# Adding the residual with accumulating DMAs instead of a load and a GpSimd add, in an eight-core attention-and-gate kernel

## Chip, cores and metric

The kernel runs on all 8 cores of one Trainium2 chip. Each core works on its own two sequences of 2048 tokens and no data passes between cores. The metric is device time in microseconds of the slowest core; lower is better.

## What is computed

The input x has shape 16 x 2048 x 1024, float32. The reference, cut to what matters:

```python
xn = layernorm(x)                                  # over the last axis
q, k, v = xn @ Wq.T, xn @ Wk.T, xn @ Wv.T          # 16 heads of 64
s = sliding_window_attention(q, k, v, 128) @ Wo.T  # each query sees itself and 127 keys before it
ql = clip(round(xn / lhs_scale), -127, 127)        # int8 levels, one scale per row of xn
qr = clip(round(rhs / rhs_scale), -127, 127)       # one scale per column of rhs
g = silu((ql @ qr) * lhs_scale * rhs_scale)
return x + s * g
```

The last line is what the change touches: the product s * g and the sum with x.

## The kernel before

A core's 4096 rows are cut into 32 chunks of 128 rows (`NC = 32`, counted by `c`). A row lies on a partition, so a chunk of x is one 128 x 1024 float32 tile of 512 KB. The program is written out by hand per engine; every engine works through its own list in order, and semaphores join the lists.

TensorE's list (`pe_order`) goes through one slot per chunk, and each slot has four gaps. In gap b stand the scores S(c, b) of four heads and the product with the values A(c, b-1), and then groups of projections: Q and K of the next pair of chunks, V of chunk c+2, the quantized matmul F of chunk c-2 and the output projection O of chunk c-2 (`LAG = 2`). In the last two slots (c = 30 and 31) Q, K and V are gone, and a gap holds one F or O group alone. Behind slot 31 stand F and O of chunks 30 and 31 (`last_groups`).

Around a chunk's end the steps are these. F goes through VectorE (`zev`, L388), a tanh on ScalarE (`th`, L579) and VectorE again (`gate`, L395), which leaves silu in `gg`. `t1` (L402, VectorE) multiplies a half (h = 0 or 1) of O in PSUM by `gg` and writes the half of `tt`. `add` (L823, GpSimd) adds the residual: it reads `tt` and the chunk of x that lies in one of three buffers `xr0` to `xr2` and writes the sum over it. `store` (L243, on SyncE's queue) then writes the 512 KB to y. The chunk of x in `xr` has been loaded by `load_xr` (L218), a second load of x: the first (`load_x`, L211, buffers `xs`) feeds the normalization and is overwritten there. For the last chunk, half 1 is added on VectorE (`add_last`, L410), and the two halves are stored apart (`store_last`, L249). GpSimd also computes 1/sqrt(variance) of chunk c+4 (`rstd`, L806 to L816) in each slot, and at the start it issues the weight loads (L839), which are its only DMAs.

The mask of the scores (`msk`, L367) is a VectorE multiply of two tiles in SBUF; A(c, b) waits for it.

SyncE's queue is in order. In the round of slot c it holds: the transpose of the attention output of chunk c-1 (`t_ao`, L238), the store of chunk c-3, the load of x of chunk c+5 (L211), the two transposes of chunk c+4 (`t_xn` L226, `t_ql` L232), and `load_xr` of chunk c-1. What stands behind the store waits until the store's own wait is over. Names such as xr, xs, zz and gg are SBUF tiles, pj, psc and pav are PSUM banks.

Of the kernel before, what the change touches and what calls it, by code (L numbers as in the profile page):

```python
# [10 lines left out]
ALU = mybir.AluOpType  # L11
# [3 lines left out]
NC = 32  # L15
# [3 lines left out]
XS, XR, QLR, VR, NSM, LAG = 4, 3, 7, 6, 8, 2  # L19
# [89 lines left out]
def build():  # L109
    nc = bass.Bass("TRN2", target_bir_lowering=False)  # L110
    dram = lambda n, shp, dt, k="ExternalInput": nc.dram_tensor(n, shp, dt, kind=k).ap()
    x_h = dram("x", [NC * 128, D], F32)
# [11 lines left out]
    bank, before = {}, {}  # L124
# [6 lines left out]
    with ExitStack() as es:  # L131
# [4 lines left out]
        xr = [sb(f"xr{i}", 1024, F32) for i in range(XR)]  # L136
# [8 lines left out]
        ao = [sb(f"ao{i}", 1024, BF16) for i in range(2)]  # L145
        aot = [sb(f"aot{i}", 1024, BF16) for i in range(2)]
        zb, tb = sb("zz", 1024, F32), sb("tt", 1024, F32)
        zz, tt = [[t[:, h * 512:(h + 1) * 512] for h in range(2)] for t in (zb, tb)]
        gg = [sb(f"gg{i}", 1024, F32) for i in range(2)]
        rsb = sb("rsb", 1024, F32)  # L150
        mask = sb("mask_s", 256, BF16)
# [9 lines left out]
        banks = [p[:] for p in pj + pav] + [psc[:, 0:512], psc[:, 512:1024]]  # L161

        names = ["t", "a", "v", "p", "lm", "li", "lb", "stl"]
        names += [f"w{w}{k}" for w in "qkvo" for k in range(8)]
        names += [f"lx{i}" for i in range(XS)] + [f"lr{i}" for i in range(XR)] + [f"st{i}" for i in range(XR)]
        names += [f"{n}{i}" for n in ("txn", "tql", "tao") for i in range(2)]
        names += [f"rh{i}" for i in range(8)]
        S = {n: es.enter_context(nc.semaphore("s_" + n)) for n in names}
# [5 lines left out]
        def op(fn, sem=None, tag=None, n=1):  # L174
            if tok[0].emit:
                i = fn()
                if sem is not None:
                    i.then_inc(S[sem], n)
            if sem is not None:
                tok[0].add(sem, n, tag)  # L180

        def need(eng, sem, tag):
            if tok[0].emit:
                eng.wait_ge(S[sem], tok[0].named[(sem, tag)])

        def landed(eng, sem, nth):
            if tok[0].emit:
                eng.wait_ge(S[sem], 16 * (nth + 1))

        def own(eng, sem):  # L190
            if tok[0].emit:
                eng.wait_ge(S[sem], tok[0].count[sem])
# [5 lines left out]
        def view(t, off, *dims):  # L198
            return bass.AP(t, off, [[t.shape[1], 128]] + [list(d) for d in dims])
# [8 lines left out]
        def load_x(sync, c):  # L208
            if c >= XS:
                need(sync, "v", ("ql", c - XS))  # L210
            op(lambda: sync.dma_start(xs[c % XS][:], x_h[c * 128:(c + 1) * 128, :]), f"lx{c % XS}", c, 16)  # L211

        def load_xr(sync, c):
            if c >= XR:
                landed(sync, f"st{c % XR}", c // XR - 1)
            else:
                need(sync, "t", ("TR", 7, 1))
            op(lambda: sync.dma_start(xr[c % XR][:], x_h[c * 128:(c + 1) * 128, :]), f"lr{c % XR}", c, 16)  # L218

        def t_xn(sync, c):  # L220
            need(sync, "v", ("xn", c))
            sp = c // 2 - 2
            need(sync, "t", ("V", 2 * sp + 1, 1))
            need(sync, "t", ("K", sp, 3))
            o = view(xnt[(c // 2) % 2], (c % 2) * 128, (256, 8), (1, 128))
            op(lambda: sync.dma_start_transpose(o, view(xnr[c % 2], 0, (128, 8), (1, 128))), f"txn{c % 2}", c, 16)  # L226

        def t_ql(sync, c):
            need(sync, "v", ("ql", c))
            if c >= QLR:  # L230
                need(sync, "t", ("F", c - QLR, 1))
            op(lambda: sync.dma_start_transpose(view(qlt[c % QLR], 0, (128, 8), (1, 128)),  # L232
                                                view(qlr[c % 2], 0, (128, 8), (1, 128))), f"tql{c % 2}", c, 16)

        def t_ao(sync, c):
            need(sync, "v", ("norm", c, 3))
            need(sync, "t", ("O", c - 2, 1) if c >= 2 else ("TR", 1 - c, 1))
            op(lambda: sync.dma_start_transpose(view(aot[c % 2], 0, (128, 8), (1, 128)),  # L238
                                                view(ao[c % 2], 0, (128, 8), (1, 128))), f"tao{c % 2}", c, 16)

        def store(sync, c):
            need(sync, "p", ("add", c, 1))
            op(lambda: sync.dma_start(y_h[c * 128:(c + 1) * 128, :], xr[c % XR][:]), f"st{c % XR}", c, 16)  # L243

        def store_last(sync):
            c = NC - 1
            for h, sem in enumerate((f"st{c % XR}", "stl")):
                need(sync, "pv"[h], ("add", c, h))
                op(lambda h=h: sync.dma_start(y_h[c * 128:(c + 1) * 128, h * 512:(h + 1) * 512],  # L249
                                              xr[c % XR][:, h * 512:(h + 1) * 512]), sem, c, 16)  # L250

        def load_rh(sync, i):
            if i == 7:
                need(sync, "p", ("rcast", 0))
            op(lambda: sync.dma_start(stage[i], rhst_h[i * 128:(i + 1) * 128, :]), f"rh{i}", 0, 16)

        def emit_sync(sync):
            for c in range(4):
                load_x(sync, c)
            landed(sync, "wk5", 0)  # L260
            load_x(sync, 4)
            load_x(sync, 5)
            landed(sync, "wv6", 0)
            for i in range(4):
                load_rh(sync, i)
            load_x(sync, 6)
            for i in range(4, 8):
                load_rh(sync, i)
            load_x(sync, 7)
            t_ao(sync, 0)  # L270
            t_ao(sync, 1)
            t_xn(sync, 6)
            for c in range(3):
                load_xr(sync, c)
            load_x(sync, 8)
            t_xn(sync, 7)
            t_ql(sync, 6)
            t_ql(sync, 7)
            t_ao(sync, 2)
            for c in range(4, NC):  # L280
                t_ao(sync, c - 1)
                if c == 4:
                    store(sync, 0)
                store(sync, c - 3)
                if c < NC - 5:
                    load_x(sync, c + 5)
                if c < NC - 4:
                    t_xn(sync, c + 4)
                    t_ql(sync, c + 4)
                load_xr(sync, c - 1)  # L290
            t_ao(sync, NC - 1)
            for c in (NC - 3, NC - 2):
                if c == NC - 2:
                    load_xr(sync, NC - 1)
                store(sync, c)
            store_last(sync)
            for i in range(XR):
                landed(sync, f"st{i}", (NC - 1 - i) // XR)
            landed(sync, "stl", 0)
# [97 lines left out]
        def t1(v, c, h):  # L397
            need(v, "t", ("O", c, h))
            need(v, "v", ("g", c, h))
            if c:  # L400
                need(v, "p", ("add", c - 1, h))
            op(lambda: v.tensor_tensor(tt[h], banks[bank["O", c, h]], gg[c % 2][:, h * 512:(h + 1) * 512],  # L402
                                       ALU.mult), "v", ("ev", "O", c, h))

        def add_last(v):
            c = NC - 1
            landed(v, f"lr{c % XR}", c // XR)
            own(v, "v")
            r = xr[c % XR][:, 512:1024]
            op(lambda: v.tensor_tensor(r, tt[1], r, ALU.add), "v", ("add", c, 1))  # L410

        def rabs(v, i):
            landed(v, f"rh{i}", 0)
# [21 lines left out]
        def evac_v(v, g):  # L435
            k, i, h = g
            if k in ("Q", "K"):
                need(v, "t", g)
                dst = (qt if k == "Q" else kt)[i % 2]
                op(lambda: v.tensor_copy(dst[:, h * 512:(h + 1) * 512], banks[bank[g]]), "v", ("ev",) + g)  # L440
            elif k == "F":
                zev(v, i, h)
            elif k == "O":
                t1(v, i, h)
            elif evacuator(g) == "v":
                ev_t(v, g)

        def emit_vector(v):
# [87 lines left out]
            for c in range(NC - LAG, NC):  # L536
                for h in range(2):
                    t1(v, c, h)
            add_last(v)


# [274 lines left out]
            op(lambda: p.tensor_tensor(f(RSTD), f(YT), f(Y0), ALU.mult), "p", ("rstd", c))  # L816

        def add(p, c, h):
            need(p, "v", ("ev", "O", c, h))
            if h == 0:  # L820
                landed(p, f"lr{c % XR}", c // XR)
            r = xr[c % XR][:, h * 512:(h + 1) * 512]
            op(lambda: p.tensor_tensor(r, tt[h], r, ALU.add), "p", ("add", c, h))  # L823

        def rq_p(p, i):
            need(p, "v", ("rsc", i - i % 2))
# [15 lines left out]
        def emit_gpsimd(p):  # L842
# [34 lines left out]
            for g in last_groups()[2 * LAG:-1]:  # L877
                add(p, *g[1:])

        programs = [emit_sync, emit_vector, emit_scalar, emit_tensor, emit_gpsimd]  # L880
        for f in programs:
            f(None)
        tok[0] = Tokens(tok[0].named)

        @block.sync
        def _(sync):
            emit_sync(sync)
# [42 lines left out]
```

## Time and profile before

| | us |
|---|---|
| median of 3 runs | 697.18 (696.71 to 697.42) |
| span of the profiled execution, slowest core (core 7) | 698.4 |
| spans of all 8 cores | 693.8 to 698.4 |
| TensorE busy, core 7 | 668.7 (96%) |
| VectorE busy | 477.0 (68%) |
| ScalarE busy | 344.8 (49%) |
| GpSimd busy | 177.8 (25%) |

The page gives one execution of the slowest core, and its span runs from the first to the last instruction. Busy shares are averages over stages with different limits. The chain that ended last is followed back from the last instruction, at each step to what released it. A wait at the end of the program, for a store to land, is part of the span. The profiled execution's span is 1.2 us above the median of the timed runs; nothing else of it is given, so sums are made on the span and their difference is carried to the median.

### The profile page before, as it was taken

To read this page: it belongs to the slowest core of one execution; us is meant where nothing else is said; L and a number is where in the kernel's file an instruction comes from. 1 tells how busy PE (TensorE), PEld (TensorE's weight loads), DVE (VectorE), ACT (ScalarE), POOL (GpSimd) and SP (SyncE) were. 2 spreads that over 40 slices of the span, in tenths; PEclk is the share of its full clock that TensorE was granted. 3 is DMA by queue.
4 is the path that set the end of the run, shared out by engine and by line. 5 is a ranking of instruction groups with operands and counts; after the bars stand their busy time and mean duration, and the time that the engine had idled before them with its cause. 6 is when DMAs were issued, how large, how long until landed. Compare 5 with 4: busy or idle time off the path is not lost.

```text
span 698.4 us, 17033 instructions; the slowest of 8 cores (693.8 to 698.4 us)
## 1 busy us (share of the span) xinstructions
PE 668.7 (96%) x5756; PEld 414.4 (59%) x5756; DVE 477.0 (68%) x936; ACT 344.8 (49%) x475; POOL 177.8 (25%) x295
## 2 busy tenths in 40 slices
PE   2899999899999999999999999999999999999987
PEld 1784465556665566666655666666556666665543
DVE  4636566767777776777777677777777677755595
ACT  2424776355544545555445455554454555534441
POOL 4601480122222212222222122122221222211122
PEclk9989899999999999999999999999999999999999
DMA  8998187265466555556554555546564654452144
GB/s 195 157 195 247 63 123 179 57 150 116 121 137 117 114 113 112 118 122 127 136 122 107 116 112 118 125 121 139 118 110 101 125 114 118 103 122 66 53 111 137
DMA packets 108948, 86.21 MB, mean 123 GB/s; under 512 B 91072, under 2 KB 91328, under 8 KB 108864
## 3 DMA queue, kind: packets, MB, share of 16 engines
q1 hardware_dynamic: 103824, 76.56, 48.1%
q0 software_dynamic: 4608, 8.39, 7.9%
q8 instruction: 49, 0.80, 0.5%
q14 instruction: 35, 0.29, 0.2%
q10 hardware_dynamic: 432, 0.16, 0.1%
HBM read 54.69 MB, written 16.78 MB: 102 GB/s over the span
## 4 chain that ended last, share of the span: by engine, by line
PE 88%; DVE 5%; issue 3%; POOL 1%; ACT 1%; DMA 1%; DVEq 0%; POOLq 0%; ACTq 0%
PE pj L670 43%; PE pj L661 29%; PE psc L754 5%; PE pav L782 4%; PE pav L784 2%; PE pav L661 1%; PE psc L661 1%; DVE sm L305 1%; DVE ee L367 1%; PE pj L655 1%; DVE sm L337 1%; PE psc L743 1%; DMA xs<-x 1%; ACT ee L573 1%; DVE sm L414 0%
## 5 line engine op out<-in xcount | busy, mean ns | idle before, releaser
L823 POOL TENSOR_TENSOR xr<-tt,xr 128x512 f32<-128x512 f32 x63 | 79.7, 1266 | 381.3 <-DVE sm L376 320.5
L573 ACT ACTIVATE ee<-psc 128x1024 bf16<-128x1024 f32 (+1 forms) x128 | 128.3, 1002 | 96.1 <-PE psc L754 95.7
L670 PE MATMUL pj<-qrhs,qlt 128*128 128x512 bf16 x512 | 120.5, 379 | 0.0
L670 PE MATMUL pj<-wo,aot 128*128 128x512 bf16 x512 | 120.0, 379 | 0.0
L367 DVE TENSOR_TENSOR ee<-ee,mask_s 128x1024 bf16<-128x1024 bf16 (+1 forms) x116 | 113.9, 982 | 7.5 <-ACT ee L573 3.0
L670 PE MATMUL pj<-wv,xnt 128*128 128x512 bf16 x480 | 114.9, 383 | 0.0
L661 PE MATMUL pj<-xnt,wq 128*128 128x256 bf16 x960 | 113.9, 275 | 0.8 <-DVE sm L305 0.8
L661 PE MATMUL pj<-xnt,wk 128*128 128x256 bf16 x960 | 114.5, 276 | 0.0
L402 DVE TENSOR_TENSOR tt<-pj,gg 128x512 f32<-128x512 f32 x64 | 44.1, 691 | 90.3 <-PE pj L670 86.8
L661 PEld LDWEIGHTS pj<-xnt,wk 128*128 128x128 bf16 x960 | 94.1, 99 | 17.9
L661 PEld LDWEIGHTS pj<-xnt,wq 128*128 128x128 bf16 x960 | 93.4, 98 | 18.1 <-issue 1.1
L670 PEld LDWEIGHTS pj<-wo,aot 128*128 128x128 bf16 x512 | 49.8, 98 | 59.2
L670 PEld LDWEIGHTS pj<-qrhs,qlt 128*128 128x128 bf16 x512 | 46.1, 98 | 46.2
L670 PEld LDWEIGHTS pj<-wv,xnt 128*128 128x128 bf16 x480 | 45.3, 99 | 45.0 <-issue 3.8
L545 ACT ACTIVATE xs<-xs,sm 128x1024 f32<-128x1024 f32 x32 | 36.6, 1148 | 66.9 <-DVE xnr L332 66.9
L378 DVE TENSOR_TENSOR ao<-pav,sm 128x256 bf16<-128x256 f32 x128 | 54.4, 425 | 13.3
L556 ACT CAST kt<-pj 128x512 bf16<-128x512 f32 x60 | 34.6, 580 | 48.5 <-PE pj L661 47.6
L562 ACT CAST vv<-pj 128x512 bf16<-128x512 f32 x60 | 35.0, 590 | 44.8 <-PE pj L670 44.8
L556 ACT CAST qt<-pj 128x512 bf16<-128x512 f32 x60 | 33.5, 579 | 47.5 <-PE pj L661 47.3
L754 PEld LDWEIGHTS psc<-qt,kt 64*128 64x128 bf16 x992 | 28.0, 94 | 44.5 <-issue 44.5
L388 DVE SCALAR_TENSOR_TENSOR zz<-pj,sm,rsb 128x512 f32<-128x512 f32 x64 | 47.8, 747 | 8.5 <-PE pj L670 4.7
L754 PE MATMUL psc<-qt,kt 64*128 64x128 bf16 x992 | 50.0, 219 | 1.2 <-ACT ee L573 1.2
(114 smaller groups left out, 690.5 us busy)
## 6 DMA issues: line engine op xcount, KB each, us to landing
xs<-x SPq DMA_DIRECT2D x32, 512.0 KB, 6.0
xr<-x SPq DMA_DIRECT2D x32, 512.0 KB, 5.0
y<-xr SPq DMA_DIRECT2D x31, 512.0 KB, 4.4
wq<-wqt POOLq DMA_DIRECT2D x8, 256.0 KB, 9.4
wk<-wkt POOLq DMA_DIRECT2D x8, 256.0 KB, 10.6
wv<-wvt POOLq DMA_DIRECT2D x8, 256.0 KB, 22.0
wo<-wot POOLq DMA_DIRECT2D x8, 256.0 KB, 6.4
gg<-rhst SPq DMA_DIRECT2D x3, 512.0 KB, 4.9
```

Source lines behind the costliest of these rows:

```text
L367: op(lambda: v.tensor_tensor(a, a, m, ALU.mult), "v", ("mask", c, b))
L378: op(lambda: v.tensor_tensor(view(ao[c % 2], b * 256, (64, 4), (1, 64)), view(p, 0, (66, 4), (1, 64)), bass.AP(sm, C_RS + 4 * (b % 2), [[S ...
L388: op(lambda: v.scalar_tensor_tensor(zz[h], banks[bank["F", c, h]], col(c, LSH), rsb[:, h * 512:(h + 1) * 512], ALU.mult, ALU.mult), "v", ( ...
L402: op(lambda: v.tensor_tensor(tt[h], banks[bank["O", c, h]], gg[c % 2][:, h * 512:(h + 1) * 512], ALU.mult), "v", ("ev", "O", c, h))
L545: op(lambda: a.activation(xs[c % XS][:], xs[c % XS][:], AF.Identity, scale=-1.0, bias=col(c, MEAN)), "a", ("cen", c))
L556: op(lambda: a.copy(dst[:, g * 512:(g + 1) * 512], banks[bank[k, s, g]]), "a", ("ev", k, s, g))
L562: op(lambda: a.copy(view(vv[c % VR], h * 8 * 65, (65, 8), (1, 64)), banks[bank["V", c, h]].rearrange("p (n d) -> p n d", d=64)), "a", ("ev ...
L573: op(lambda: a.activation(o, i, AF.Exp, scale=0.125), "a", ("exp", c, b))
L661: yield [(lambda kc=kc, m=m: t.matmul(p[:, m * 256:(m + 1) * 256], w[:, kc * 1024 + (2 * j + m) * 128:kc * 1024 + (2 * j + m + 1) * 128], ...
L670: yield [lambda kc=kc: t.matmul(p[:], src[:, off + kc * step:off + kc * step + 128], w[:, kc * 1024 + j * 512:kc * 1024 + (j + 1) * 512], ...
L754: todo.append(lambda m=m, kk=kk, ko=ko, rows=rows, q0=q0: t.matmul(psc[:, q0:q0 + 128], kk[rows, m * 256 + ko:m * 256 + ko + 128], qt[s % ...
L823: op(lambda: p.tensor_tensor(r, tt[h], r, ALU.add), "p", ("add", c, h))
```

## The change

Line numbers in this section's text are those of the kernel before, unless the new kernel is named.

- `load_xr` is gone: x is no longer loaded into `xr` ahead of the product.
- `t1` writes the product into the half of `xr` itself instead of `tt`. It no longer waits for the add of the chunk before, but for the store that last read this `xr` buffer.
- `add` on GpSimd no longer computes, for chunks 0 to 30: at half 1 it issues one DMA that reads the chunk of x from memory and adds it into `xr` (`accum_op=ALU.add`). At half 0 it does nothing.
- `store` waits until this accumulating DMA has landed, where it waited for GpSimd's add.
- The last chunk is added by engines as before, half 0 on GpSimd and half 1 on VectorE. Its x is loaded into the free tile `tt` (`tb`) by `load_last`, on SyncE's queue behind the last `t_ao`.

```diff
-        def load_xr(sync, c):
-            if c >= XR:
-                landed(sync, f"st{c % XR}", c // XR - 1)
-            else:
-                need(sync, "t", ("TR", 7, 1))
-            op(lambda: sync.dma_start(xr[c % XR][:], x_h[c * 128:(c + 1) * 128, :]), f"lr{c % XR}", c, 16)
+        def load_last(sync):
+            need(sync, "v", ("ql", NC - 4))
+            op(lambda: sync.dma_start(tb[:], x_h[(NC - 1) * 128:NC * 128, :]), "ll", 0, 16)
...
         def store(sync, c):
-            need(sync, "p", ("add", c, 1))
+            landed(sync, f"lr{c % XR}", c // XR)
...
         def t1(v, c, h):
             need(v, "t", ("O", c, h))
             need(v, "v", ("g", c, h))
-            if c:
-                need(v, "p", ("add", c - 1, h))
-            op(lambda: v.tensor_tensor(tt[h], banks[bank["O", c, h]], gg[c % 2][:, h * 512:(h + 1) * 512],
-                                       ALU.mult), "v", ("ev", "O", c, h))
+            if c >= XR:
+                landed(v, f"st{c % XR}", c // XR - 1)
+            elif h == 0:
+                need(v, "t", ("TR", 7, 1))
+            op(lambda: v.tensor_tensor(xr[c % XR][:, h * 512:(h + 1) * 512], banks[bank["O", c, h]],
+                                       gg[c % 2][:, h * 512:(h + 1) * 512], ALU.mult), "v", ("ev", "O", c, h))
...
         def add(p, c, h):
-            need(p, "v", ("ev", "O", c, h))
-            if h == 0:
-                landed(p, f"lr{c % XR}", c // XR)
-            r = xr[c % XR][:, h * 512:(h + 1) * 512]
-            op(lambda: p.tensor_tensor(r, tt[h], r, ALU.add), "p", ("add", c, h))
+            if c == NC - 1:
+                need(p, "v", ("ev", "O", c, 0))
+                landed(p, "ll", 0)
+                r = xr[c % XR][:, 0:512]
+                op(lambda: p.tensor_tensor(r, tb[:, 0:512], r, ALU.add), "p", ("add", c, 0))
+            elif h == 1:
+                need(p, "v", ("ev", "O", c, 1))
+                op(lambda: p.dma_start(xr[c % XR][:], x_h[c * 128:(c + 1) * 128, :], accum_op=ALU.add),
+                   f"lr{c % XR}", c, 16)
```

Three places show how the instructions move. The first is SyncE's queue in the steady state, one round of a slot. In brackets stand the semaphores that an instruction waits for: s_p is GpSimd's work, s_v VectorE's, s_t TensorE's, s_lr0 to s_lr2 the landing of x in that `xr` buffer, s_st0 to s_st2 the landing of a store from it. Before:

```order
L238 DMA_TRANSPOSE aot1<-ao1 128x8x128 [waits s_v,s_t]
L243 DMA y<-xr1 128x1024 [waits s_p]
L211 DMA xs3<-x 128x1024 [waits s_v]
L226 DMA_TRANSPOSE xnt1<-xnr0 128x8x128 [waits s_v,s_t]
L232 DMA_TRANSPOSE qlt0<-qlr0 128x8x128 [waits s_v,s_t]
L218 DMA xr0<-x 128x1024 [waits s_st0]
```

And of the new kernel:

```order
L235 DMA_TRANSPOSE aot1<-ao1 128x8x128 [waits s_v,s_t]
L240 DMA y<-xr0 128x1024 [waits s_lr0]
L211 DMA xs1<-x 128x1024 [waits s_v]
L223 DMA_TRANSPOSE xnt0<-xnr0 128x8x128 [waits s_v,s_t]
L229 DMA_TRANSPOSE qlt2<-qlr0 128x8x128 [waits s_v,s_t]
```

The second load of x has left the queue, and the store's wait is now for a DMA's landing; the load of x for the normalization and two transposes stand behind it as before.

The second place is the end of SyncE's queue, from the last transpose of the attention output (L238 before, L235 now). Before:

```order
L238 DMA_TRANSPOSE aot1<-ao1 128x8x128 [waits s_v,s_t]
L243 DMA y<-xr2 128x1024 [waits s_p]
L218 DMA xr1<-x 128x1024 [waits s_st1]
L243 DMA y<-xr0 128x1024 [waits s_p]
L249 DMA y<-xr1 128x512 [waits s_p]
L249 DMA y<-xr1 128x512 [waits s_v]
```

And now:

```order
L235 DMA_TRANSPOSE aot1<-ao1 128x8x128 [waits s_v,s_t]
L215 DMA tt<-x 128x1024 [waits s_v]
L240 DMA y<-xr2 128x1024 [waits s_lr2]
L240 DMA y<-xr0 128x1024 [waits s_lr0]
L246 DMA y<-xr1 128x512 [waits s_p]
L246 DMA y<-xr1 128x512 [waits s_v]
```

The store of chunk 30 (from xr0) now waits for the accumulating DMA of chunk 30, and the two half stores of chunk 31 (from xr1) stand behind it in the queue.

The third place is the end of GpSimd's list, the adds of chunks 29, 30 and 31 (xr2, xr0, xr1). Before:

```order
L823 TENSOR_TENSOR xr2<-tt,xr2 128x512 [waits s_v,s_lr2]
L823 TENSOR_TENSOR xr2<-tt,xr2 128x512 [waits s_v]
L823 TENSOR_TENSOR xr0<-tt,xr0 128x512 [waits s_v,s_lr0]
L823 TENSOR_TENSOR xr0<-tt,xr0 128x512 [waits s_v]
L823 TENSOR_TENSOR xr1<-tt,xr1 128x512 [waits s_v,s_lr1]
```

And now, the DMAs of chunks 27 to 30 and the one add that is left, of chunk 31:

```order
L821 DMA xr0<-x 128x1024 [waits s_v]
L821 DMA xr1<-x 128x1024 [waits s_v]
L821 DMA xr2<-x 128x1024 [waits s_v]
L821 DMA xr0<-x 128x1024 [waits s_v]
L818 TENSOR_TENSOR xr1<-tt,xr1 128x512 [waits s_v,s_ll]
```

Two half adds of a chunk have become one DMA, issued when VectorE has written the second half of the product.

## Rows read from the trace of the kernel before

**Rows 1.** The page: the chain that ended last, by engine.
```profile
PE 88%; DVE 5%; issue 3%; POOL 1%; ACT 1%; DMA 1%; DVEq 0%; POOLq 0%; ACTq 0%
```

**Rows 2.** Busy time of each engine in two stretches.
```profile
core 7: us, PE busy (x) PEld busy (x) DVE busy (x) ACT busy (x) POOL busy (x), PEclk, DMA share, GB/s
158.00:640.00 482.00, 482.00 (x4200) 299.81 (x4198) 346.07 (x666) 247.23 (x335) 110.27 (x187) 1.00 0.54 116
...
660.00:699.00 39.00, 31.51 (x242) 14.67 (x240) 28.07 (x49) 11.76 (x15) 9.04 (x8) 0.99 0.47 129
```

**Rows 3.** Chain that ended last, slots 29 to 31: start us, us, what.
```profile
657.88 0.33 PE psc L754 x8
658.20 0.14 PE pav L782
...
667.30 1.49 DVE ee L367
...
669.03 0.19 PE pav L782
...
677.87 1.49 DVE ee L367
```

**Rows 4.** Timeline, masks and an add in slots 29 to 31: start us, us, engine, line, operation.
```profile
659.49 1.28 DVE L367 TENSOR_TENSOR ee<-ee,mask_s 128x1024 bf16<-128x1024 bf16 x1
...
664.87 0.69 DVE L367 TENSOR_TENSOR ee<-ee,mask_s 128x1024 bf16<-128x1024 bf16 x1
...
666.97 1.26 POOL L823 TENSOR_TENSOR xr<-tt,xr 128x512 f32<-128x512 f32 x1 [6.75 <-DVE sm L376]
...
668.00 0.40 PE L754 MATMUL psc<-qt,kt 64*128 64x128 bf16 x8
...
670.17 1.17 DVE L367 TENSOR_TENSOR ee<-ee,mask_s 128x1024 bf16<-128x1024 bf16 x1
```

**Rows 5.** Timeline, end of the program.
```profile
690.62 0.69 DVE L402 TENSOR_TENSOR tt<-pj,gg 128x512 f32<-128x512 f32 x1 [0.58 <-PE pj L670]
...
692.80 0.34 SPq L243 DMA_DIRECT2D y<-xr  x1
...
694.07 0.69 DVE L402 TENSOR_TENSOR tt<-pj,gg 128x512 f32<-128x512 f32 x1 [0.67 <-PE pj L670]
...
694.95 1.02 SPq L249 DMA_DIRECT2D y<-xr  x2
```

**Rows 6.** DMAs issued from 686 to 699 us: 40 slices of the stretch, then issue to landing.
```profile
GB/s 126 176 176 151 328 214 113 38 0 0 0 0 0 0 0 0 0 0 0 0 0 0 25 227 391 403 429 164 0 6 347 366 366 384 145 0 0 0 0 0
y<-xr SPq DMA_DIRECT2D x1, 512.0 KB, 2.8
y<-xr SPq DMA_DIRECT2D x2, 256.0 KB, 2.4
```

**Rows 7.** Landing times by line: L218, L211, then GpSimd's L839.
```profile
DMA to landing us min/median/max: 4.2/5.0/7.3
...
DMA to landing us min/median/max: 3.9/6.0/12.2
...
L839 POOL DMA_DIRECT2D wo<-wot x8: 535/547/618, 91.9 to 100.5; - x8
...
DMA to landing us min/median/max: 3.8/10.1/25.0
```

**Rows 8.** DMAs issued from 98.5 to 99.2 us, the first of four GpSimd weight loads.
```profile
wo<-wot POOLq DMA_DIRECT2D x1, 256.0 KB, 5.0
```

**Rows 9.** Timeline, one round of SyncE's queue in the steady state, and its reader.
```profile
317.89 0.69 DVE L402 TENSOR_TENSOR tt<-pj,gg 128x512 f32<-128x512 f32 x1 [1.42 <-PE pj L670]
...
320.69 0.49 SPq L243 DMA_DIRECT2D y<-xr  x1
321.27 0.40 SPq L211 DMA_DIRECT2D xs<-x  x1
...
340.53 1.27 DVE L305 BATCH_NORM_STATS2 sm<-xs 128x6 f32<-128x512 f32 x2
```

More of the change, by code:

```diff
@@ L147, in build @@
         zb, tb = sb("zz", 1024, F32), sb("tt", 1024, F32)
-        zz, tt = [[t[:, h * 512:(h + 1) * 512] for h in range(2)] for t in (zb, tb)]
+        zz = [zb[:, h * 512:(h + 1) * 512] for h in range(2)]
         gg = [sb(f"gg{i}", 1024, F32) for i in range(2)]
@@ L164, in build @@
         names += [f"w{w}{k}" for w in "qkvo" for k in range(8)]
-        names += [f"lx{i}" for i in range(XS)] + [f"lr{i}" for i in range(XR)] + [f"st{i}" for i in range(XR)]
+        names += [f"lx{i}" for i in range(XS)] + [f"lr{i}" for i in range(XR)] + [f"st{i}" for i in range(XR)] + ["ll"]
         names += [f"{n}{i}" for n in ("txn", "tql", "tao") for i in range(2)]
@@ L272, in emit_sync @@
             t_xn(sync, 6)
-            for c in range(3):
-                load_xr(sync, c)
             load_x(sync, 8)
@@ L289, in emit_sync @@
                     t_ql(sync, c + 4)
-                load_xr(sync, c - 1)
             t_ao(sync, NC - 1)
+            load_last(sync)
             for c in (NC - 3, NC - 2):
-                if c == NC - 2:
-                    load_xr(sync, NC - 1)
                 store(sync, c)
@@ L399, in t1 @@
             need(v, "v", ("g", c, h))
-            if c:
-                need(v, "p", ("add", c - 1, h))
-            op(lambda: v.tensor_tensor(tt[h], banks[bank["O", c, h]], gg[c % 2][:, h * 512:(h + 1) * 512],
-                                       ALU.mult), "v", ("ev", "O", c, h))
+            if c >= XR:
[4 more added lines that the diff above has]
+                                       gg[c % 2][:, h * 512:(h + 1) * 512], ALU.mult), "v", ("ev", "O", c, h))
         def add_last(v):
             c = NC - 1
-            landed(v, f"lr{c % XR}", c // XR)
+            landed(v, "ll", 0)
             own(v, "v")
             r = xr[c % XR][:, 512:1024]
-            op(lambda: v.tensor_tensor(r, tt[1], r, ALU.add), "v", ("add", c, 1))
+            op(lambda: v.tensor_tensor(r, tb[:, 512:1024], r, ALU.add), "v", ("add", c, 1))
         def rabs(v, i):
```

## The prediction

> **What bounds the kernel now.** I read the page's chain first, then the busy time by stretch, then the chain and the timeline of the last 40 us. The chain lies 88% on TensorE, 5% on VectorE and 1% on GpSimd [rows 1]. By stretch the picture is sharper. From 158 to 640 us TensorE is busy in all of the 482.00 us at full granted clock, while GpSimd is busy in 110.27 us and VectorE in 346.07 us [rows 2]. So nothing that makes GpSimd, VectorE or the DMAs lighter can shorten that stretch; they can only lengthen it by becoming late. From 660 us on TensorE is busy in 31.51 of 39 us, and there other engines end waits [rows 2]. Two places count. In slots 30 and 31 the chain runs through a mask of 1.49 us each time, which releases A on TensorE [rows 3]. At the end it runs from the last O group over VectorE and SyncE to the landing of the last stores [rows 5, 6].
>
> **Part 1: the GpSimd adds go (63 become 1).** In the steady state GpSimd loses two adds of 1.26 us per chunk [rows 4] and gains one DMA issue of about 0.55 us, as a weight load takes it [rows 7]. TensorE's full stretch hides both, so I price them at nothing.
>
> Not hidden is what the adds do to VectorE. A mask beside no add takes 0.69 us [rows 4]. The masks at 667.30 and 677.87 take 1.49 us, and they are the two on the chain [rows 3]; the first begins 0.33 us after a GpSimd add, at 666.97 [rows 4], and the second repeats this a slot later. Without the add the first ends at 667.30 + 0.69 = 667.99, and A could be released 0.24 us later, at 668.23. But the scores S stand ahead of A on TensorE: they start at 668.00 [rows 4], and where nothing holds it, A follows 0.3 us behind S (657.88 and 658.20 [rows 3]), so it starts at 668.33 and not at 669.03. That gives 0.70 us, twice: **-1.4 us**. The adds beside these masks are those of half 0, where the new kernel does nothing at all on GpSimd, so no DMA issue takes their place. The bounds are 0 (if the doubling had another cause) and -1.6 (2 x 0.80, the masks' own excess).
>
> **Part 2: the store waits for a DMA, in the steady state.** Take the round whose second `t1` starts at 317.89 [rows 9]. It ends at 318.58. Before, the add followed and the store was issued at 320.69. Now GpSimd issues the accumulating DMA at about 318.8, and store, load of x, two transposes and the next attention transpose stand behind its landing, L us later. The tightest consumer is the load of x, whose tile VectorE reads at 340.53 [rows 9]. Behind the store's issue of 0.6 us the load takes 6.0 us in the median [rows 7], so it is in time as long as 318.8 + L + 0.6 + 6.0 < 340.5, that is L < 15. The transposes behind it are wanted no sooner than the next slot, some 20 us after this one. I take 0, with the cover spent from L = 15 on. That the 32 loads of `xr` leave SyncE's queue is worth nothing either, since nobody waits for them.
>
> **Part 3: `t1` writes `xr`.** The operation is the same 0.69 us. Its new wait is for the store three chunks back, issued about two slots (40 us) earlier and landing in about 4 us. Cost 0.
>
> **Part 4: the end.** This is the term that decides. The second half of chunk 30's product is ready at 690.62 + 0.69 = 691.31 [rows 5]. Before, the add came next, the store of chunk 30 was issued at 692.80 and was out of the way when the last half store was issued at 694.95 + 1.02 - 0.34 = 695.63; that landed 2.4 us later, at 698.0, and the span ended 0.4 us behind, at 698.4 [rows 5, 6]. Now the three stores wait in line behind the accumulating DMA:
>
> - issue on GpSimd: 691.31 + 0.2 = 691.5, less the 1.4 us of part 1: 690.1
> - landing: 690.1 + L
> - three stores, 1 MB together, issued at once. The store of 512 KB alone landed in 2.8 us and its data ran at 391 to 429 GB/s [rows 6], thus 1.3 us of data and 1.5 us of latency; 1 MB is 2.6 + 1.5 = 4.1 us
> - 0.1 us for SyncE to pick up the landing and 0.3 to 0.4 us behind the last landing
>
> End = 690.1 + L + 0.1 + 4.1 + 0.35 = 694.65 + L, against 698.4: a difference of **L - 3.8 us**, with part 1 in it.
>
> **What L is.** No row shows an accumulating DMA. Below it stands the fastest DMA that GpSimd issued, 3.8 us [rows 7]. In the middle stand a load of the same 512 KB by SyncE, 5.0 us in the median and 4.2 at least [rows 7], and a GpSimd weight load, the first of four, with 512 KB of float32 read and 256 KB written, 5.0 us [rows 8]. Above stand the median of GpSimd's loads, 10.1 us [rows 7], which queued behind one another, and the longest load of x, 12.2 us. The two rows of 5.0 are the nearest in size. An accumulation has to read the 512 KB in SBUF as well; at the store's 400 GB/s that is 1.3 us more. I take L = 5.0 + 1.3 = 6.3 us.
>
> The Trainium skill speaks against this. "DMA: Bandwidth & Descriptors", section on the anatomy of one DMA on the GpSimd path, gives about 2.0 us plus bytes / 436 GB/s; for 512 KB that is an estimate of 3.2 us, and the sum by it would be -0.6 us. The trace does not agree with it: the weight load above took 5.0 us and not the 2.6 of its 256 KB written. Nor does the page price the accumulation.
>
> **The sum.** Part 1 -1.4, parts 2 and 3 zero, part 4 +3.9 (with L = 6.3): +2.5 us on the span of 698.4, so 700.9. Carried to the median of the runs shown: 697.18 + 2.5 = **699.7 us**, 0.36% slower. About 0.2%, or 1.4 us, is what a measurement of this kernel can tell from no change. By the formula it is passed upwards from L = 5.2 on.
>
> **The rivals.**
>
> *Short landing, no change.* The engines' second read overlaps the first, the end of the program has no other traffic, and L is 3.8 to 5.2. The rows of 3.8 and 4.2 speak for it, and the skill's formula named above would give the same verdict; against it speaks that both 5.0 rows are loads without accumulation. Time at L = 3.8: 697.2; at 5.0: 698.4.
>
> *Faster.* The freed VectorE gives back more than two masks. In slots 30 and 31 the masks at 659.5 and 670.2 are stretched too (1.28 and 1.17 us [rows 4]), and the chain is on VectorE for most of 660 to 680. If these two shortened it by their 0.6 and 0.5 us, and the accumulating DMA landed like the quiet store in 2.8 us, the sum is 2.8 - 3.8 - 1.1 = -2.1 us, that is 695.1. It decides where L is below 3.5. Against it: the chain passes those two masks by, through exp and through an F group, and no GpSimd DMA of this trace landed so fast.
>
> *Long landing at the end.* The accumulation runs at a fraction of a copy's rate. L from 9 to 15 gives 702.4 to 708.4; at 10.1 it is 703.5. Only the end pays.
>
> *SyncE's queue becomes the bound.* From L = 15 on the load of x comes late in every slot, and the pitch of a slot grows by L - 15. At L = 25.0, the longest landing of a GpSimd load [rows 7], 10 us in each of the 23 rounds with a load would be 230 us: about 930 us. The DMA engines' share of 0.54 in the steady state [rows 2] speaks against it, since the same bytes come from memory as before.
>
> *It does not do what it says* would mean that the 31 DMAs do not stand in for the adds; the lists of instructions show that they do, so this gets no share.
>
> **Chances.** The forecast (L from 5.2 to 9, 698.6 to 702.4): 0.55. Short landing: 0.17. Faster: 0.08. Long landing: 0.16. SyncE as the bound: 0.04. Slower by over 0.2% is the first and the last two, 0.75; within 0.2% 0.17; faster 0.08. The range reaches down to L = 3.8, 697.1, and up to L = 10.6, 704.0; it leaves out about 0.1 on each side.
>
> **What would show it.** In the new profile TensorE should still be busy all through 158 to 640 us. No mask should take over 0.8 us beside a half 0, and the chain should show A released about 0.7 us sooner in each of slots 30 and 31, so that TensorE's last group ends near 692.7 instead of 694.1. The 31 issues of L821 should show a median landing near 6 us. The last three stores should start together, behind the landing of chunk 30's DMA, and not behind VectorE's last add. The forecast is wrong if L821 lands in under 5 us or over 9 us, or if VectorE's first statistics of a chunk (L298 now) wait for a DMA.

## The result and the profile after

The new kernel takes 699.13 us in the median against 697.35 us before; the ratio is 1.0022 with a 95% interval of 1.0013 to 1.0030. It is slower by 0.9 to 2.1 us. Timed a second time, the ratio was 1.0021 (1.0012 to 1.0030). Now and then an execution of any of these kernels takes some per cent longer while one die shows a lower granted clock (one of 788.86 us among the ten of the new kernel); the ratios here and below leave those out.

First how spans and times go together. The profiled run of the new kernel took 698.93 us and its span is 697.4 us, so 1.5 us lie outside the span. By the same 1.5 us the kernel before's span of 698.4 us would be a time of about 699.9, above its median: on its core 7 the granted clock was 0.93 from 20 to 100 us, where core 4, whose span is 4.6 us shorter, had 1.00. Spans of two executions therefore can't be subtracted here. What can be compared are stretches within a core, and two serve below. They are read from VectorE's timeline of each core, one profiled run per kernel.

| | mask in slot 29 to last `t1` | last `t1` to end of span, median (8 cores) |
|---|---|---|
| before | 38.56 us | 4.27 us (3.90 to 4.57) |
| new | 36.48 us | 7.74 us (7.49 to 8.04) |
| difference | -2.1 us | +3.5 us |

The "mask in slot 29" is the one that took 1.19 us in the kernel before; its start is the same distance from the last `t1` (L402, now L397) on every core of one kernel to within 0.1 us. The sum is +1.4 us, which is the measured difference.

The steady state is as it was [rows 2]. The busy time of each engine, core 5 of the new kernel:

```profile
core 5: us, PE busy (x) PEld busy (x) DVE busy (x) ACT busy (x) POOL busy (x), PEclk, DMA share, GB/s
...
158.00:640.00 482.00, 482.00 (x4211) 300.37 (x4208) 317.80 (x662) 246.43 (x335) 64.30 (x162) 1.00 0.61 116
```

TensorE is busy in all of it. VectorE lost 28 us of work and GpSimd 46 us, and nobody got anything for it. The DMA engines' share is 0.61 where it was 0.54, at the same 116 GB/s: the same bytes take more of their time. (Over all cores the share ran from 0.45 to 0.54 before and from 0.55 to 0.61 now.)

Slots 29 to 31, where TensorE does wait. First TensorE's waits between 655 and 699 us in the kernel before (engine, line, waited for: us in total, times, longest), then in the new one:

```profile
PE pav L782 <- DVE ee L367: 2.1, 3, 1.0
```

```profile
PE pav L777 <- DVE ee L360: 0.2, 1, 0.2
```

Three waits for masks have become one of 0.2 us. Beside the three, the kernel before has a fourth, which the profile puts down to issue:

```profile
PE pav L782 <- issue: 0.2, 1, 0.2
```

It ends at 671.70, 0.36 us after the end of the mask of 670.17 [rows 4]. The wait of 0.51 us shown below ends 0.35 us after its own mask, so this one too can be taken as a wait for a mask. The first of the three lies in a slot that the chain of waits crosses on other engines; TensorE's timeline of the kernel before shows it:

```profile
660.21 0.40 PE L754 MATMUL psc<-qt,kt 64*128 64x128 bf16 x8
661.12 0.19 PE L782 MATMUL pav<-vv,ee 128*128 128x65 bf16 x1 [0.51 <-DVE ee L367]
```

That is the A which the mask of 659.49, 1.28 us long, releases [rows 4]. In the new kernel every full mask takes 0.68 or 0.69 us, and the chain through these slots lies on TensorE.

The trace of the kernel before also shows how an add stretches a mask. On each core 56 masks begin while an add is running. Of these, 54 end 0.54 to 0.56 us after that add's end, whatever their start; the other two end 0.28 us after it. That is why in slots 29 to 31 the length runs from 1.17 us (begun 0.64 us into the add) to 1.49 us (begun 0.33 us into it).

The end, new kernel, the timeline of VectorE, GpSimd and SyncE's queue; it answers to [rows 5]:

```profile
686.26 0.69 DVE L397 TENSOR_TENSOR xr<-pj,gg 128x512 f32<-128x512 f32 x1 [0.58 <-PE pj L665]
...
689.72 0.69 DVE L397 TENSOR_TENSOR xr<-pj,gg 128x512 f32<-128x512 f32 x1 [0.67 <-PE pj L665]
690.51 0.69 DVE L405 TENSOR_TENSOR xr<-tt,xr 128x512 f32<-128x512 f32 x1
```

```profile
687.49 0.86 POOL L821 DMA_DIRECT2D xr<-x  x1 [10.15 <-DVE xr L397]
```

```profile
693.08 0.33 SPq L240 DMA_DIRECT2D y<-xr  x1
693.50 1.21 SPq L246 DMA_DIRECT2D y<-xr  x2
```

VectorE's last add ends at 691.20, and SyncE issues its first store only at 693.08: it waits for chunk 30's accumulating DMA, issued at 687.49 and landed 5.5 us later. Then three stores go out together. In the kernel before the same store had been issued 1.3 us ahead of the last `t1` [rows 5]. The landing of the 31 accumulating DMAs (us, least, median, most):

```profile
DMA to landing us min/median/max: 5.4/6.1/8.7
```

### The profile page after: what moved, and what is told of

Same layout as the page of the kernel before. It is cut to its first block, busy times and chain, and to the rows that moved or that the text cites. A ratio compares the mean times of both kernels' runs of the same rounds, so it can differ in the third digit from the quotient of the medians.

```text
span 697.4 us, 16877 instructions; the slowest of 8 cores (693.8 to 697.4 us)
## 1 busy us (share of the span) xinstructions
PE 665.0 (95%) x5756; PEld 413.6 (59%) x5756; DVE 445.7 (64%) x936; ACT 344.2 (49%) x475; POOL 121.1 (17%) x264
## 4 chain that ended last, share of the span: by engine, by line
PE 91%; DVE 3%; issue 2%; ACT 1%; POOL 1%; DMA 1%; DVEq 0%; POOLq 0%; ACTq 0%
PE pj L665 46%; PE pj L656 29%; PE psc L749 6%; PE pav L777 4%; PE pav L779 2%; PE pav L656 1%; PE psc L656 1%; DMA xs<-x 1%; PE pj L650 1%; PE psc L738 1%; DVE sm L298 1%; PE pav L665 0%; ACT ee L568 0%; PE psc L665 0%; DVE sm L330 0%
## 5 line engine op out<-in xcount | busy, mean ns | idle before, releaser
L397 DVE TENSOR_TENSOR xr<-pj,gg 128x512 f32<-128x512 f32 x64 | 44.1, 691 | 114.0 <-PE pj L665 109.6
L656 PE MATMUL pj<-xnt,wq 128*128 128x256 bf16 x960 | 115.4, 277 | 0.8 <-DVE sm L298 0.8
L665 PE MATMUL pj<-wv,xnt 128*128 128x512 bf16 x480 | 113.4, 379 | 0.0
L821 POOL DMA_DIRECT2D xr<-x x31 | 27.5, 889 | 449.2 <-DVE sm L369 435.3
L360 DVE TENSOR_TENSOR ee<-ee,mask_s 128x1024 bf16<-128x1024 bf16 (+1 forms) x116 | 79.0, 681 | 9.5 <-ACT ee L568 3.3
```

The lines of the kernel that those rows point to most:

```text
L360: op(lambda: v.tensor_tensor(a, a, m, ALU.mult), "v", ("mask", c, b))
L397: op(lambda: v.tensor_tensor(xr[c % XR][:, h * 512:(h + 1) * 512], banks[bank["O", c, h]], gg[c % 2][:, h * 512:(h + 1) * 512], ALU.mult), ...
L656: yield [(lambda kc=kc, m=m: t.matmul(p[:, m * 256:(m + 1) * 256], w[:, kc * 1024 + (2 * j + m) * 128:kc * 1024 + (2 * j + m + 1) * 128], ...
L665: yield [lambda kc=kc: t.matmul(p[:], src[:, off + kc * step:off + kc * step + 128], w[:, kc * 1024 + j * 512:kc * 1024 + (j + 1) * 512], ...
```

## The experiments

**The end alone.** Chunk 30 is added by GpSimd from x loaded into a free buffer, so no store at the end waits for an accumulating DMA.

```diff
+            elif c == NC - 2:
+                need(p, "v", ("ev", "O", c, h))
+                landed(p, "l2", 0)
+                r = xr[c % XR][:, h * 512:(h + 1) * 512]
+                op(lambda: p.tensor_tensor(r, xs[0][:, h * 512:(h + 1) * 512], r, ALU.add), "p", ("add", c, h))
```

> The new kernel, but chunk 30 is also added by GpSimd (two halves of 128x512), from x loaded into a free xs buffer, as chunk 31 is; chunks 0 to 29 keep their accumulating DMAs. Theory (the loss is all in the end: three stores stand behind the landing of chunk 30's DMA): the time from the last product's start to the end of the span falls from about 7.7 us to the 4.2 us of the kernel before, the 2.1 us saved in slots 29 to 31 stay, so about 695.3 us, ratio 0.997. Rival (the accumulating DMAs cost something spread over the run, such as contention): the end still shortens, but the ratio stays at 1.000 or above.

Measured: 697.61 us, ratio 0.9998 (0.9989 to 1.0008). The stretch from slot 29 to the last `t1` stayed at 36.5 us, but the last `t1` to the end fell only from 7.7 to 6.2 us and not to 4.2. Neither theory had that, and the ratio of 1.000 that the rival named came about for another reason. SyncE's queue was in time. Its stores left as before, and the last one landed 2.2 to 2.6 us ahead of the span's end. What ended the span was GpSimd. The trace holds one more GpSimd record than the timeline lists, the DRAIN that closes its program. These are its lengths, from the raw records, with the number of DMAs that GpSimd issued:

| kernel | GpSimd DMAs | DRAIN, us | ends ahead of the span's end, us |
|---|---|---|---|
| before | 32 | 4.00 | 0.4 to 1.1 |
| new | 63 | 6.52 to 6.81 | 1.45 to 1.86 |
| chunk 30 by GpSimd | 62 | 6.45 | 0.23 (it ends the span) |
| 31 plain copies | 63 | 6.52 | 0.4 to 1.2 |

The record of the DRAIN begins with GpSimd's last add, so the add's 1.26 us are in it. From 32 to 63 DMAs it grows by 2.52 us, 0.081 us each on average. So the theory on SyncE's end held, and a second limit stood 2 us behind it. Two experiments further down test this.

**The order of the last stores.** The two half stores of chunk 31 go ahead of the store of chunk 30.

```diff
-            for c in (NC - 3, NC - 2):
-                store(sync, c)
-            store_last(sync)
+            store(sync, NC - 3)
+            store_last(sync)
+            store(sync, NC - 2)
```

> The new kernel with the two half stores of chunk 31 issued ahead of the store of chunk 30 on SyncE's queue. Theory (1 MB of stores behind one landing): only 512 KB is left behind the landing, so the end shortens by the 1.3 us that 512 KB take at 400 GB/s, last product to end 7.7 -> 6.4 us, time 697.8 us, ratio 1.0005. Rival (only the landing of the accumulating DMA and the latency of one store count): no change, 699.1 us.

Measured: 698.16 us, ratio 1.0011 (1.0002 to 1.0019), last `t1` to end 6.5 us in the median (6.3 to 7.3). So taking 512 KB from behind the landing is worth about 1.2 us. By the ratios the time is 0.8 us below the new kernel's, but the two intervals overlap; the stretch at the end shows it more plainly. The DRAIN was close behind here: it ended 0.2 to 0.8 us ahead of the span's end, and on core 6 at the same 0.23 us as in the kernel above, so there the DRAIN and no longer the stores ended it.

**Which masks cost what.** In the kernel before, single GpSimd adds are cut from 512 to 8 columns. First those of half 0 of chunks 28 and 29, the ones that I had priced:

```diff
+            n = 8 if (c, h) in ((28, 0), (29, 0)) else 512
+            r = xr[c % XR][:, h * 512:h * 512 + n]
+            op(lambda: p.tensor_tensor(r, tt[h][:, 0:n], r, ALU.add), "p", ("add", c, h))
```

> The kernel before, with two of its 63 GpSimd adds cut from 512 to 8 columns (half 0 of chunks 28 and 29; the rest of those two sums is left out). Theory (each chain mask is doubled by the add that begins just before it): the masks after them take 0.69 us and the time from the mask of slot 29 (length 1.19) to the last product, 38.56 us on every core before, falls by 1.4 us to 37.15 us. Rival (VectorE's total work sets the pace there, and only all adds together matter): less than 0.5 us.

Measured: mask in slot 29 to last `t1` 37.39 us, so -1.17 us and not the -1.4 expected. The masks behind the cut adds took 0.68 us. Then those of half 1 of chunks 27 and 28, with the condition `(c, h) in ((27, 1), (28, 1))`:

> The kernel before, with the adds of half 1 of chunks 27 and 28 cut from 512 to 8 columns (the rest of those two sums is left out). My prediction priced them at 0, since the chain of waits passes their masks by. Revised theory, from TensorE's waits of 0.51 and 0.20 us beside masks of 1.28 and 1.17 us: the time from the mask of slot 29 to the last product falls from 38.56 by 0.7 us to 37.9 us. By the prediction it stays at 38.56 us.

Measured: 37.88 us, -0.68 us. The prediction's 0 is refuted; TensorE's waits had the right size for the pair. TensorE's waits from 650 us on, first with half 0 cut, then with half 1 cut:

```profile
PE pav L782 <- DVE ee L367: 1.0, 2, 0.5
PE pav L782 <- issue: 0.2, 1, 0.2
```

```profile
PE pav L782 <- DVE ee L367: 1.7, 2, 1.0
```

Each cut leaves two waits for masks, and the two cuts together (-1.85) come near the -2.1 of the new kernel. They don't add up exactly: with half 0 cut, the wait for the later mask of half 1 is 0.52 us where it had been 0.20, and with half 1 cut, the waits for the two masks of half 0 are 0.71 and 1.03 us where they had been 0.63 and 0.96. A wait that is taken away is in part taken over by the next. The line numbers in these answers are those of the kernel before. One execution each stands behind the two numbers; they are the same on all eight cores to 0.1 us.

**All adds short.** The same with all adds of chunks 0 to 29, everything else as before (condition `c < NC - 2`).

> The kernel before, with the adds of chunks 0 to 29 cut from 512 to 8 columns (the rest of those sums is left out); loads, stores and waits are as before. Theory (the GpSimd adds cost only what they stretch masks in slots 29 to 31): 2.1 us faster than before, 695.3 us, ratio 0.997, with the time from the mask of slot 29 to the last product at 36.5 us. Rival (the gain there came from the DMAs that left SyncE's queue, or from GpSimd's earlier work): ratio 1.000.

Measured: 695.73 us, ratio 0.9963 (0.9950 to 0.9976); 36.3 us from slot 29 to the last `t1`, and 3.9 to 4.6 us from there to the end. With the loads of `xr`, SyncE's queue and the stores untouched, taking away what stretches the masks gives the whole gain of part 1, and a little more than the new kernel has of it.

**What the landing consists of.** The 31 DMAs copy instead of accumulating (`accum_op=ALU.add` is taken out).

> The new kernel with the accumulation taken off its 31 GpSimd DMAs: they copy x over the product, so the product is left out of the output. Theory (the accumulation costs a second read, 1.3 us): landing in the median falls from 6.1 to about 4.8 us, at the end from 5.5 to 4.2. Rival (a DMA from GpSimd lands late because of its issue, not of the addition): landing stays at 5.8 or above.

Measured, landing of the 31 copies:

```profile
DMA to landing us min/median/max: 4.1/4.6/5.2
```

The accumulation costs 1.5 us in the median by these two answers, which are of core 6 here and of core 5 for the 6.1. Core by core the medians are 4.3 to 4.8 us for the copies and 5.6 to 6.1 for the accumulations, a difference of 0.9 to 1.9 us. The last of them, chunk 30's, landed in 4.2 to 4.7 us as a copy and in 5.4 to 5.9 as an accumulation, and the last `t1` to the end took 6.7 us in the median, 1.1 less than in the new kernel. The rate at which this last one moves shows where the time goes. Forty slices of 684 to 695 us, first the plain copy (core 6), then the accumulation (core 7 of the new kernel); in each the first group is the DMA into `xr` and the second the stores:

```profile
GB/s 15 0 0 0 0 0 0 0 0 0 0 0 0 0 0 0 179 89 209 328 372 402 298 45 15 0 0 0 0 0 402 417 357 447 335 358 395 395 380 313
```

```profile
GB/s 0 0 0 0 0 0 0 0 0 0 30 74 89 104 149 164 209 194 119 179 238 223 119 30 15 0 0 0 0 179 432 343 417 462 283 380 380 410 387 142
```

The same 512 KB moved at up to 402 GB/s as a copy and at no more than 238 GB/s with the addition. GpSimd also takes longer to issue it, 0.89 us against 0.63 in the median.

**How much room SyncE's round has.** For chunks 3 to 23 SyncE does extra loads, each waited for, between the landing and the store.

```diff
+            if 3 <= c < NC - 8:
+                for k in range(1):
+                    op(lambda: sync.dma_start(tb[:], x_h[c * 128:(c + 1) * 128, :]), "dl", None, 16)
+                    own(sync, "dl")
```

> The new kernel; for chunks 3 to 23 SyncE also loads 512 KB into a free tile and waits for its landing before each store. That makes the wait ahead of the store about 11 us long instead of 6.1. Theory (the round has room for 15 us): TensorE stays busy all through 158 to 580 us and the time is that of the new kernel, 699 us. Rival (SyncE's queue is already near its limit): about 5 us in each of 21 rounds, 800 us.

Measured: one run of 699.68 us. The extra load took 4.2 us (322.91 to the store's issue at 327.10), so the wait ahead of the store is 10 us long. TensorE did not notice, but part of the cover was used up. In the new kernel the load of x landed 6.6 to 8.6 us ahead of its first reader in the tightest of these rounds of each core, over its two profiled runs; here it is 1.2 to 5.3 us. TensorE's stretch:

```profile
158.00:580.00 422.00, 422.00 (x3685) 262.69 (x3682) 283.09 (x592) 217.14 (x295) 58.09 (x148) 1.00 0.65 144
```

With `range(3)`:

> The same with three such loads, one after the other, so the wait ahead of the store is about 21 us. Theory (room for 15 us): the load of x comes about 5 to 6 us late in each of 21 rounds, 800 to 825 us, and VectorE's first statistics wait for that load. Rival (the limit lies elsewhere, at 20 us or more): 699 to 720 us.

Measured: one run of 785.09 us. The three loads took 11 us (318.97 to 329.95) and not 15, so the wait is about 17 us long. The same stretch, and the waits that are new (engine, line, waited for: us in total, times, longest):

```profile
158.00:580.00 422.00, 367.61 (x3056) 225.23 (x3052) 235.70 (x492) 183.64 (x249) 46.10 (x124) 0.93 0.75 162
```

```profile
PE pj L660 <- DMA xnt<-xnr: 59.4, 10, 9.5
DVE sm L302 <- DMA xs<-x: 59.2, 16, 8.5
```

The limit lies between 10 and 17 us, which holds my 15. The cost is 86 us over 21 rounds, 4 us a round. The pitch rule of the prediction gives 2 us a round with its bound of 15 and 4 with a bound of 13, so either the bound was too high or the rule too mild; these two runs don't tell which. The 6.6 to 8.6 us by which x was early in the tightest rounds, behind a landing of about 6, would put the bound for them at 13 to 15. VectorE's statistics wait for the load as expected, TensorE also waits for the transposes, and its granted clock in this stretch is down to 0.93.

**The DRAIN, tested.** First the way round it. Chunks 30 and 31 are added by engines, all four halves on VectorE, so GpSimd is through some 13 us ahead of the end.

```diff
+            t1(v, NC - 2, 0)
+            t1(v, NC - 2, 1)
+            add_v(v, NC - 2, 0)
+            add_v(v, NC - 2, 1)
+            for h in range(2):
+                t1(v, NC - 1, h)
+                add_v(v, NC - 1, h)
```

> As the kernel with chunks 30 and 31 added by engines, but all four of these half adds are on VectorE, so the last work of GpSimd is the accumulating DMA of chunk 29, some 13 us ahead of the end. Theory (with 62 DMAs issued, GpSimd's closing DRAIN takes 6.4 us from its last add on and ended the span 2.3 us behind SyncE's last landing): the last product to the end falls from 6.2 to 4.0 us and the ratio from 0.9998 to 0.997, 695.5 us. Rival (the DRAIN waits for something at the end of the program, not for GpSimd's own last work): the end stays at 6.2 us and the ratio at 1.000.

Measured: 695.61 us, ratio 0.9970 (0.9959 to 0.9981), last `t1` to end 4.06 us in the median. It beats both kernels. GpSimd's DRAIN now ends 8.6 to 9.8 us ahead of the span's end. Here it took 8.2 to 8.8 us, longer than with the same 62 DMAs before: its record begins when GpSimd issues its last DMA, and on all eight cores it ends 2.58 us after that DMA has landed. So the number of DMAs is not all that counts. In the new kernel's runs too, wherever the DRAIN took over 6.53 us (up to 7.16), it ended 2.62 us after the last landing. It ends no sooner than that, and no sooner than its count of DMAs allows. VectorE and SyncE's queue at the end, core 0:

```profile
687.27 1.29 DVE L409 TENSOR_TENSOR xr<-xs,xr 128x512 f32<-128x512 f32 x2 [1.10 <-DMA xs<-x]
688.48 0.68 DVE L401 TENSOR_TENSOR xr<-pj,gg 128x512 f32<-128x512 f32 x1
688.63 0.34 SPq L244 DMA_DIRECT2D y<-xr  x1
...
689.87 0.68 DVE L401 TENSOR_TENSOR xr<-pj,gg 128x512 f32<-128x512 f32 x1
690.03 1.73 SPq L250 DMA_DIRECT2D y<-xr  x2
690.66 0.69 DVE L409 TENSOR_TENSOR xr<-tt,xr 128x512 f32<-128x512 f32 x1
```

On this core VectorE waits 1.1 us for the x of chunk 30, whose load stands late in SyncE's queue, and that delays the last `t1`: it starts 1.19 us after TensorE's last matmul, where the new kernel has 0.24 us on every core. The same holds for cores 3 (1.34) and 5 (0.94); cores 0 and 3 are the two longest of this run. Their stretch from slot 29 to the last `t1` is 37.4 and 37.6 us, so up to 1.1 us is still to be had by loading this x sooner. That was not tried.

Then the number of DMAs alone. The kernel before gets 31 small ones:

```diff
+            if h == 1 and c < NC - 1:
+                op(lambda: p.dma_start(dmy[:, c * 8:c * 8 + 8], x_h[c * 128:(c + 1) * 128, 0:8]), "dm", None, 16)
```

> The kernel before, with one small GpSimd DMA more (4 KB into an unused tile) behind the second add of each of chunks 0 to 30, so GpSimd issues 63 DMAs like the new kernel instead of 32. Theory (the closing DRAIN costs 0.08 us per DMA that GpSimd has issued, 4.0 us at 32 and 6.5 us at 63, whatever they move): DRAIN 6.5 us, and since it ended 0.4 to 1.1 us ahead of the span's end before, the last product to the end grows from 4.2 to about 6.1 us; the rest stays; ratio 1.0025. Rival (only long or accumulating DMAs make it long): DRAIN 4.0 us, ratio 1.000.

Measured: 700.04 us, ratio 1.0038 (1.0025 to 1.0051). The DRAIN took 6.52 us on every core, as with 63 DMAs of 512 KB or 256 KB, and ended 0.23 us ahead of the span's end. Last `t1` to end is 6.27 us on every core, +2.0. The stretch from slot 29 to the last `t1` is 38.6 us, unchanged. So 31 DMAs of 4 KB, for whose data nobody waits until the end, cost 0.38% by the ratio, and no less than 0.25%. The interval reaches above what the end explains (2.0 us is 0.29%, and lies within it).

**The new kernel again,** on the same chip as these two:

> The new kernel again, beside the two others on the same chip: ratio 1.002 as before.

Measured: 699.05 us, ratio 1.0021 (1.0012 to 1.0030), DRAIN 6.5 us (7.2 on one core), last `t1` to end 7.5 to 8.4 us.

## Why the prediction came out, and where its terms did not

The prediction was 699.7 us with the forecast case reaching from 698.6 to 702.4; the time is 699.13 and the direction was right. The change itself was put at +2.5 us (0.36%) and measured +1.5 us (0.22%, interval 0.13 to 0.30). The time is nearer to the forecast than the change is, in part because the kernel before measured 0.17 us more beside it than in the runs that the sum started from. Its two terms were both too unfavourable, one by a step and one by size.

- **Part 1, the masks: a step failed.** I took the gain from the two masks that lie on the chain, 2 x 0.70 = 1.4 us. It was 2.1 us, outside the bounds of 0 to 1.6 us that I gave this term. The failing sentence is that the chain passes the masks at 659.5 and 670.2 by, and their adds therefore cost nothing. The short adds of half 1 gave 0.68 us. TensorE had waited 0.51 and 0.20 us for those two masks. The chain follows one releaser at each step, and on the way back from a later wait it had gone over VectorE and ScalarE past the first of them. The second did lie on it, as 0.20 us of issue at 671.49 behind the scores of 671.16, which I had not read as a wait for the mask. TensorE's own waits counted three, and a fourth under issue. The half that I did price was a little too high taken alone: 1.17 us where I had 1.4.
- **Part 1, the cause: shown.** With the adds cut short and nothing else changed, the masks behind them take 0.68 or 0.69 us and the stretch is 36.3 us.
- **Part 2, no cost in the steady state: right.** TensorE is busy throughout, and a wait lengthened to 10 us still cost nothing. The issue on GpSimd took 0.89 us and not 0.55, also for nothing. The bound of 15 us lies between the two measured points. The price at 17 us was too low by half, through the bound or through the rule.
- **Part 3: right.** `t1` takes 0.69 us as before.
- **Part 4, the end: the mechanism right, the size near.** The landing was put at 6.3 us and is 6.1 in the median, 5.5 at the end. Its parts were put at 5.0 + 1.3 and measured 4.6 + 1.5, so two errors offset each other in part, which is luck. GpSimd took up the work 0.54 us after `t1`'s end and not 0.2. Stores and end were put at 4.45 us and took 4.3. Together the end costs +3.5 us where the sum had +3.9.
- **The rivals.** "Short landing" fell with a landing of 6.1 us. "Faster" had its half on the masks confirmed (0.7 us of its 1.1) and its half on the landing not. "SyncE's queue becomes the bound" exists, but between 4 and 11 us past the landing of 6.1.
- **What nobody had:** GpSimd's DRAIN. In the new kernel it ends 1.45 us or more ahead of the end and costs nothing, so it did not touch the forecast. It took the next gain, since the same change without the slow end (0.9998) stayed 2 us behind what SyncE allowed.

The account closes: -2.1 and +3.5 make +1.4 us; measured +1.5 (ratio 1.0022 of 697.35). Without the +3.5 the ratio is 0.9970, -2.1 us (interval -1.3 to -2.9). That this is the same 2.1 says little: in that kernel three of eight cores lose 0.7 to 1.1 us again ahead of the last product, and the end is 0.2 us shorter than before.

## What to carry to other kernels

A change that takes work off idle engines pays only where something waits for them. To find those places, read the waits of the engine that bounds the kernel, all of them, and not the one chain that ended last. In this kernel a DMA in the place of an engine's operation cost nothing where TensorE was busy throughout, and was paid in full behind the last product; in such a case give the last one or two rounds the old short path. And look at what closes the program of each engine: GpSimd's DRAIN was 2.5 us longer with 63 DMAs than with 32, and also waited for the last of them to land, so GpSimd's work should end well ahead of the last store.

## What the runs showed of the hardware

- GpSimd's closing DRAIN took 4.00 us after 32 DMAs, 6.45 after 62 and 6.52 after 63 where its record began with an add of 1.26 us, the same for accumulations of 512 KB, for plain copies and for 31 loads of 4 KB. That is 0.081 us per DMA between 32 and 63. Where the last DMA landed late, the DRAIN ended 2.6 us after that landing, and so took up to 8.8 us. Why it counts the DMAs was not tried.
- An accumulating DMA of 512 KB into SBUF landed in 5.6 to 6.1 us (medians of the eight cores), a plain copy in its place in 4.3 to 4.8. Its data moved at no more than 238 GB/s against 402 in the runs looked at, and its issue on GpSimd took 0.89 against 0.63 us.
- A VectorE multiply of two SBUF tiles (0.69 us) begun 0.33 us after a GpSimd add of two SBUF tiles took 1.49 us; nearly all masks begun during such an add ended 0.54 to 0.56 us after its end. On each core of the new kernel 27 masks overlap the issue of a GpSimd DMA, and none of them took more than 0.69 us.
